# First expert tile: three weight low halves computed in self-attention's tail, two pieces left to the second tile, and the last wait on SyncE

### What does this kernel compute?

```python
x = x + xattn(layernorm(x), ctx_512, ...)
x = x + attn(layernorm(x), wq, w_down, wk_up, wv_up, wo)      # 16 heads of 32
# experts, on xf = layernorm(x): 8 of them, 2 for each token, hidden width 768
w, idx = top_k(xf @ Wr, 2);  w = softmax(w)
y[e] = (silu(xf @ W1[e]) * (xf @ W3[e])) @ W2[e]
x = x + sum over the two experts of w * y[e]
```

### Which lines change?

VectorE computes three more low halves of the first tile's weights inside self-attention's tail: piece 2 of slot 0 behind the last softmax, piece 0 of slot 1 between the last two tokens' logits copies, and piece 1 of slot 1 within the last `place`, ahead of its wait for TensorE's ranks. Pieces 1 and 2 of slot 1 for the second tile, which the first tile split ahead at its places 5 and 6, are now split by ScalarE and VectorE at place 0 of the second tile. The wait for the last scatters stands on SyncE's queue instead of GpSimd's.

```diff
-                def place(g):
+                def place(g, beside=None):
...
                     vR.done(dve.tensor_tensor(share[:, tiles, 1], ex[:, 0, 0:n], share[:, tiles, 0], ALU.mult), "w1")
+                    if beside is not None:
+                        beside()
                     pR.wait(dve, g, "done")
...
                 softmax_end(b)
+                first_split(0, 2)
                 residual(a)
...
                 place(len(groups) - 2)
                 logits(a)
+                first_split(1, 0)
                 logits(b)
                 choose(len(groups) - 1, (0, 1))
-                place(len(groups) - 1)
+                place(len(groups) - 1, lambda: first_split(1, 1))
...
-        def pieces_at(t, pos, place, last, done=()):
-
-            return [(at, c, q) for ahead, c, q in when[pos].get(place, []) if not (ahead and last)
-                    if ahead or (c, q) not in done for at in [following(t, pos) if ahead else (t, pos)]]
+        in_attention, left_over = [(1, 0), (1, 1)], [(1, 1), (1, 2)]
+
+        def pieces_at(t, pos, place, last):
+
+            first, second = (isinstance(t, int) and (t, pos) == (0, n) for n in range(2))
+            start = [((t, pos), c, q) for c, q in left_over] if second and place == 0 else []
+            return start + [(at, c, q) for ahead, c, q in when[pos].get(place, [])
+                            if not (ahead and last) and not (first and (c, q) in (left_over if ahead else in_attention))
+                            for at in [following(t, pos) if ahead else (t, pos)]]
...
                 by_tile(sp, tile)
+                sp.wait_ge(acc_put, 16 * chunks(N_TRIP, 1))
...
-                        splits(t, pos, j, last, ((1, 0), (1, 1)) if first else ())
+                        splits(t, pos, j, last)
...
-                split(0, 0, 0, 2)
-
...
                     scatter_acc(t, pos)
-                pool.wait_ge(acc_put, 16 * chunks(N_TRIP, 1))
```

More of the change, by code:

```diff
@@ L2133, in split, with splits @@
                     aW.done(act.copy(hi, raw), f"p{c}{q}")
-                def splits(t, pos, place, last, done=()):
-                    for (ta, pa), c, q in pieces_at(t, pos, place, last, done):
+                def splits(t, pos, place, last):
+                    for (ta, pa), c, q in pieces_at(t, pos, place, last):
                         split(ta, pa, c, q)
```

### What did one profiled run look like?

How to read it: one execution, slowest core, us unless ns; L and a number is a source line. 1 busy time by engine, 2 the same in 40 slices (tenths; PEclk the granted TensorE clock), 3 DMA queues, 4 the chain that set the end, 5 groups by cost and what they waited for, 6 DMA issues and landing times. The chain is left out here.

```text
span 1526.3 us, 39483 instructions
## 1 busy us (share of the span) xinstructions
PE 1443.4 (95%) x14944; PEld 1290.2 (85%) x14944; DVE 1086.1 (71%) x1939; ACT 808.5 (53%) x1527; POOL 544.4 (36%) x816
## 2 busy tenths in 40 slices
PE   7999999999999999987999997799999999999995
PEld 6888888888888888776778776788999999999995
DVE  3667777777777777645567677687878878787883
ACT  4666666666666666644434334244555555555551
POOL 1222222222222222215867776433333233333322
PEclk9999999999999999998999999799999999999998
DMA  6300110011100000100011015268876877787771
GB/s 233 127 23 29 29 28 28 21 28 28 28 22 27 28 22 28 29 1 1 31 37 37 31 37 168 85 183 292 279 263 233 298 257 265 252 283 252 238 241 42
DMA packets 130734, 174.11 MB, mean 114 GB/s; under 512 B 16953, under 2 KB 89337, under 8 KB 130626
## 3 DMA queue, kind: packets, MB, share of 16 engines
q1 hardware_dynamic: 120242, 145.56, 29.4%
q0 software_dynamic: 10384, 27.05, 4.9%
HBM read 157.18 MB, written 19.06 MB: 115 GB/s over the span
## 5 line engine op out<-in xcount | busy, mean ns | idle before, releaser
L2192 DVE TENSOR_TENSOR split<-raw,split 128x1024 fp32r<-128x1024 f32 x205 | 243.7, 1220 | 10.1 <-ACT split L2133 8.6
L52 PE MATMUL bank<-split_xT,split 128*128 128x256 f32 x768 | 217.3, 283 | 0.3
L54 PE MATMUL bank<-split_xT,split 128*128 128x256 f32 x768 | 216.3, 282 | 0.0
L53 PE MATMUL bank<-split_xT,split 128*128 128x256 f32 x768 | 216.3, 282 | 0.0
L2133 ACT CAST split<-raw 128x1024 fp32r<-128x1024 f32 x202 | 203.3, 1048 | 5.5 <-DMA raw<-in_L_ffn_W_dram 5.5
L591 ACT ACTIVATE Pr<-xa_s,nmax 128x257 f32<-128x257 f32 x256 | 118.7, 473 | 124.8 <-DVE nmax L687 124.8
L2153 ACT ACTIVATE sl<-bank 128x256 f32<-128x256 f32 x117 | 44.8, 384 | 245.0 <-PE bank L54 245.0
L52 PE MATMUL xa_s<-split 128*128 128x258 f32 x512 | 150.5, 294 | 1.9 <-DVE split L619 1.9
L52 PEld LDWEIGHTS bank<-split_xT,split 128*128 128x128 f32 x768 | 145.7, 190 | 6.4 <-issue 2.2
L53 PEld LDWEIGHTS bank<-split_xT,split 128*128 128x128 f32 x768 | 145.8, 190 | 3.2
L53 PE MATMUL xa_s<-split 128*128 128x258 f32 x512 | 145.6, 284 | 0.0
(11 more groups left out here) (311 smaller groups left out, 3927.4 us busy)
## 6 DMA issues: line engine op xcount, KB each, us to landing
raw<-in_L_ffn_W_dram SPq DMA_DIRECT2D x207, 512.0 KB, 6.1
raw<-in_ctx_dram SPq DMA_DIRECT2D x64, 256.0 KB, 2.6
out_dram<-x_res SPq DMA_DIRECT2D x16, 256.0 KB
xs<-xn SPq DMA_DIRECT2D x16, 256.0 KB, 2.0
x_res<-in_x_dram SPq DMA_DIRECT2D x1, 3584.0 KB, 18.6
VL<-v_last_rows SPq DMA_DIRECT2D x128, 2.0 KB, 1.5
raw_o<-in_L_xattn_Wo_dram SPq DMA_DIRECT2D x1, 1024.0 KB, 6.3
raw_q<-in_L_xattn_Wq_dram SPq DMA_DIRECT2D x1, 1024.0 KB, 9.5
```

What stands on the lines that cost most here:

```text
L52: pe.matmul(out, lh, rh, start=start, stop=False)
L53: pe.matmul(out, ll, rh, start=False, stop=False)
L54: return pe.matmul(out, lh, rl, start=False, stop=stop)
L2192: vW.done(dve.tensor_tensor(lo, raw, hi.bitcast(F32), ALU.subtract), f"p{c}{q}")
```

### How long did it take before?

| | us |
|---|---|
| time, median of 3 runs | 1527.18 (1525.34 to 1527.58) |
| the profiled execution's own time | 1528.06 |
| its span | 1526.3 |
| PE busy | 1443.4 (95%) |
| DVE busy | 1086.1 (71%) |
| ACT busy | 808.5 (53%) |
| POOL busy | 544.4 (36%) |
| DVE, all weight splits of the expert phase (205) | 243.7, mean 1.220 |
| self-attention ends, experts begin | near 983.3 |
| last scatter on POOL: start and duration | 1514.03, 1.02 |

### Faster or slower?

The kernel needs nearly the same time, 0.46% less.

| | before | changed |
|---|---|---|
| time, median of 6 runs each | 1527.8 us (1525.34 to 1529.63) | 1520.6 us (1518.23 to 1523.4) |
| ratio, 95% interval | | 0.9954 (0.9939 to 0.9968) |
| span of the profiled execution | 1526.3 us | 1519.0 us |
| first silu of the expert phase starts | 984.62 | 984.94 |
| last scatter's issue ends | 1515.05 | 1509.62 |

The change is worth 7.2 us, about 0.5%: more than was forecast, and outside the range.

A forecast was written before the change was run, and what follows sets the result against it. VectorE was taken to set the pace at the seam between self-attention's tail and the first expert tiles, TensorE from 1053 us. Sum: 1527.2 - 2.2 (seam) - 0.5 (last wait) = 1524.5 us, range 1522.0 to 1526.6.

The forecast's parts named there:

- A gain of over 0.2%: Whole kernel: chance 0.35 of being faster by over 0.2%, against 0.61 within 0.2% and 0.04 slower.
- Three low halves made in self-attention's waits bring nothing by themselves: Self-attention's tail: three pieces of 1.22 us each fit VectorE's waits; the tail ends when it did, bringing little by themselves.
- The second tile's first gating comes 2.3 us sooner: Second tile's start: two pieces leave the stretch before it, 2 x 1.14 = 2.3 us; TensorE's longest a_lo wait, 2.2 us, goes.
- TensorE would not feel the three splits ahead of the second gating: Second tile: second gating stays near 1020 with three splits ahead instead of one; TensorE is busy with down products.
- the later waits should move along: After the table: third tile's weights and first tile's scatter start 2.3 us sooner, so later waits move along.
- the seam: Between self-attention's tail and the first expert tiles, where VectorE sets the pace: -2.2 us in all.
- Time won at the seam should reach the end: From 1053 us on: TensorE sets the pace, busy 24.00 us of 24.00, so the seam's gain should last.
- The last wait on SyncE lets GpSimd close sooner: The 11 us between GpSimd's last scatter and the end: an estimated -0.5 us.
- The strongest way to end slower: Third tile: deferred pieces hold back its transfers, the 2.2 us wait returns with some 2 us half clock: 1529 us.

### Why was the prediction wrong?

The main cause of the measured gain is that VectorE finishes the table of expert tiles some 2 us sooner, because two weight splits of 1.14 us each no longer stand ahead of its last parts. Two chains hang on the table: SyncE loads the third tile's weights by it, and on GpSimd the scatter of the first tile's rows, and behind it the gather of the second tile's rows of `acc`, start after it. With both sooner, TensorE's later waits shrank or went. With nothing changed in the kernel before but the order of table and splits, it took 1524.25 us against 1528.44 (0.9978, 0.9967 to 0.999); with nothing but the two pieces left to the second tile it took 1523.83 (0.9979, 0.9965 to 0.9992). How the gain divides between weights and rows was not tried.

The rest is the last wait's queue, 0.9986 (0.9975 to 0.9997) when moved alone. The two parts multiply to 0.9964 or 0.9965, some 1522.4 us, which lies just inside the predicted 1522.0 to 1526.6; the changed kernel's own six runs gave 1520.6 (0.9954, 0.9939 to 0.9968), outside it. The intervals allow both. A gain of over 0.2% had been given a chance of 0.35.

- Three low halves made in self-attention's waits bring nothing by themselves: right. Alone they gave a ratio of 1.0001 (0.9985 to 1.0016). VectorE's waits of 2.13, 2.03 and 1.59 us shrank to 1.13, 0.89 and 0.51 us and ended within 0.3 us of where they did, and in the expert phase VectorE's wait for the third silu grew from 1.23 to 3.53 us.
- The second tile's first gating comes 2.3 us sooner, and TensorE's wait of 2.2 us there goes: right in the trace, with 2.06 us and 2.19 us. That TensorE would not feel the three splits ahead of the second gating was nearly right: it waited 0.38 us there. But all this is the smaller part. The kernel with the table first kept that wait at 2.39 us, and took 526.25 us from the first silu to the last scatter, where three executions without the wait took 524.68, 525.07 and 526.09; the times do not tell them apart.
- The earlier table was forecast to start the third tile's weights and the first tile's scatter 2.3 us sooner, and from this that "the later waits should move along", with no gain of their own; the seam was summed to -2.2 us. This step failed. Counted from the first silu, TensorE won 1.5 us up to the second tile's second down product (37.20 against 38.71), while the table came 2.1 us sooner (30.9 against 32.9), ScalarE's splits that waited for the third tile's weights 2.2 and 2.5 us (39.6 and 47.6 against 41.8 and 50.1), and the accumulation that waited for the rows of `acc` 4.3 us (54.4 against 58.7). The transfers gained on TensorE, so its waits for them did not keep their length: that of 1.47 us at the second tile's end, for weights, fell to 0.38 us, and that of 1.95 us in the third tile, for rows, went, with 1.70 us of half clock behind it. From the first silu to the last scatter the gain was 5.75 us, not 2.2. The rows behind the sum held only the waits for a_lo; the 1.95 us, a wait for the gated block in the same stretch, were not among them.
- Time won at the seam should reach the end, as TensorE is the bound from 1053 us on: right in the two traces. An accumulation on VectorE that stood 126.8 us behind the first silu stands at 121.3, 5.5 us sooner, and the last scatter 5.75.
- The last wait on SyncE lets GpSimd close sooner: right in kind, but the estimate of 0.5 us, for which no row stood, was too small. The stretch behind the last scatter was 11.24 to 11.27 us in four other executions with the wait on GpSimd, as in the 11.25 us before, and 9.34 to 9.38 us in three with it on SyncE: 1.9 us.
- The strongest way to end slower, deferred pieces that hold back the third tile's transfers, did not come about: SyncE's first load of the third tile's weights waited for the table and stood 1.74 us sooner, at 1017.87 instead of 1019.61.

What one execution shows of the later waits is in part chance. In the kernel before the first tile's scatter took 7.97 us to land behind its issue, and 5.64 to 6.23 us in all other profiled executions, so part of the 4.3 us is this one execution. With the changed kernel's expert phase and the last wait on GpSimd, TensorE did wait 1.54 us in the third tile. Of the three profiled executions with the table late (the kernel before, that with only the three low halves moved and that with only the last wait moved) two lost 1.7 us each to the half clock and one lost none, and the stretch took 530.43, 530.91 and 530.63 us all the same. What holds in all eight is the weights' wait at the second tile's end (1.47 to 2.08 us with the table late, at most 0.88 with it early) and the accumulation in the fourth tile (75.4 to 76.9 us behind the first silu against 71.4 to 72.5). That a wait in the third tile is carried to the end was seen in two traces: 2.3 us of idle work put in on VectorE brought a wait of 2.12 us and 2.4 us more, and the wait of 1.54 us just named stood beside 1.4 us more. The times of the kernel with the idle work (0.9958, 0.9944 to 0.9973) leave it undecided.

### What carries over to other kernels?

When a piece of work moves, follow what else its engine releases: a small result that other queues wait for (here a table of two rows of 22 entries) may be worth more than the wait next to it, and the cheapest change may be to put it first. A wait further on that ends with a transfer need not move with the compute; ask for each such wait what releases it, and compare how much sooner that comes with the time won by the engine that waits. Look at which queue holds the last wait: moving it took 1.9 us off the end here, which no engine row showed beforehand. And take more than one profiled execution before a single wait is given a price.

### What did the runs show of the hardware?

The kernel's end came 11.24 to 11.27 us behind the last scatter's issue when GpSimd, which had issued it, also waited for its landing (five executions), and 9.34 to 9.38 us when SyncE waited (three). The rows do not show what GpSimd does there.

A wait of TensorE of 1.95 us in the third tile (kernel before) and one of 2.07 us in the fourth (kernel with only the three low halves moved) were followed by 1.2 GHz at a cost of 1.7 us each, while waits of 2.08, 2.10, 2.12, 2.19, 2.39 and 2.40 us in other places and kernels kept 2.4 GHz. The length of TensorE's wait alone did not tell which; what did was not tried.
